# Another order for the first tiles, Pool casts for the weights, and earlier loads of the FFN's first windows

**Trace summary.** The page is one execution under the profiler, slowest core; times in us unless marked ns, Lnnn a source line. Parts: engine busy times, 40 slices in busy tenths (PEclk is TensorE's granted clock), DMA queues, the critical chain, the costliest instruction groups (busy, mean ns, idle before and its releaser), DMA issues.

```text
span 1482.5 us, 29884 instructions; the slowest of 8 cores (1477.5 to 1482.5 us)
## 1 busy us (share of the span) xinstructions
PE 1364.3 (92%) x9447; PEld 816.2 (55%) x9447; DVE 1123.9 (76%) x2029; ACT 869.6 (59%) x1256; POOL 437.3 (29%) x505
## 2 busy tenths in 40 slices
PE   3479999999999766999999999999999999999998
PEld 1134545444444444666666666666666666666653
DVE  4456676778885477788888888888888888888883
ACT  3266777478888585555555555555655555555540
POOL 4122122222220002333333433433333333324335
PEclk9789999999999989999999999999999999999999
DMA  9986899525764531221322223214213312322223
GB/s 280 180 270 224 301 310 304 183 100 176 256 238 163 147 98 16 53 63 44 72 83 48 59 72 73 59 45 100 59 44 88 73 44 61 80 63 59 55 74 86
DMA packets 121466, 177.94 MB, mean 120 GB/s; under 512 B 76452, under 2 KB 76624, under 8 KB 121312
## 3 DMA queue, kind: packets, MB, share of 16 engines
q1 hardware_dynamic: 98576, 97.13, 22.3%
q10 hardware_dynamic: 17792, 61.51, 13.1%
q0 software_dynamic: 4944, 17.39, 6.9%
HBM read 132.94 MB, written 43.07 MB: 119 GB/s over the span
## 4 chain that ended last, share of the span: by engine, by line
PE 58%; DVE 20%; issue 8%; ACT 7%; DMA 3%; DVEq 1%; ACTq 1%; SPq 1%; POOL 1%; POOLq 0%
PE bk L600 20%; PE bk L618 9%; PE bk L620 6%; PE bk L523 5%; PE bk L525 5%; DVE tapA L1080 5%; DVE mx L1099 4%; PE bT L620 3%; PE bk L583 3%; PE bk L584 3%; DVE ro L1147 2%; DVE y L1084 2%; ACT tapA L797 2%; DMA xr<-xin 2%; PE bC L565 2%
## 5 line engine op out<-in xcount | busy, mean ns | idle before, releaser
L600 PE MATMUL bk<-nTw,q 128*128 128x258 bf16 x4096 | 515.7, 276 | 34.3 <-DVE y L1084 26.6
L600 PEld LDWEIGHTS bk<-nTw,q 128*128 128x128 fp8e4 x4096 | 397.6, 98 | 155.3 <-issue 49.0
L797 ACT ACTIVATE tapA<-bk,cb_c,cw_c 128x256 f32<-128x256 f32 x512 | 282.4, 559 | 322.7 <-PE bk L600 300.8
L618 PE MATMUL bk<-q,n2T 128*128 128x512 fp8e4 x1024 | 387.6, 379 | 2.7 <-DVE n2T L1133 2.6
L1080 DVE SCALAR_TENSOR_TENSOR tapA<-bk,cw_c,tapA 128x256 f32<-128x256 f32 x512 | 245.3, 479 | 91.7 <-ACT tapA L797 87.8
L1084 DVE SCALAR_TENSOR_TENSOR y<-bk,cw_c,tapA 128x256 f32<-128x256 f32 x512 | 247.6, 484 | 63.1 <-DVE tapA L1080 22.5
L473 POOL TENSOR_TENSOR qt<-h2a,s2b 128x1024 f32<-128x1024 f32 x64 | 151.7, 2374 | 424.2 <-ACT s2b L918 217.1
L473 POOL TENSOR_TENSOR qt<-h2b,s2b 128x1024 f32<-128x1024 f32 x64 | 152.0, 2386 | 270.7 <-DVE n2T L1133 184.6
L523 PE MATMUL bk<-W1s,xnT 128*128 128x512 bf16 x512 | 197.6, 386 | 15.7 <-ACT W1s L822 13.3
L525 PE MATMUL bk<-W1s,xnT 128*128 128x512 bf16 x512 | 197.0, 385 | 0.0
L620 PE MATMUL bk<-q,n2T 128*128 128x512 fp8e4 x512 | 194.0, 379 | 0.0
(11 more groups left out here) (114 smaller groups left out, 1474.5 us busy)
## 6 DMA issues: line engine op xcount, KB each, us to landing
stg<-fw2t ACTq DMA_DIRECT2D x40, 512.0 KB, 6.7
xr<-xin SPq DMA_DIRECT2D x33, 512.0 KB, 9.3
scr_r<-rt SPq DMA_DIRECT2D x32, 512.0 KB, 4.7
ro<-scr_r SPq DMA_DIRECT2D x32, 512.0 KB, 3.5
ro<-xin POOLq DMA_DIRECT2D x32, 512.0 KB, 5.4
out<-ro SPq DMA_DIRECT2D x32, 512.0 KB, 2.9
q<-fw1t ACTq DMA_DIRECT2D x31, 512.0 KB, 9.7
q<-fw2t ACTq DMA_DIRECT2D x24, 512.0 KB, 10.0
```

The source lines that it names most:

```text
L600: i = e.matmul(bank[:, 0:258], q1[:, kc * HID + hc * 128:kc * HID + (hc + 1) * 128], nTw[:, o:o + 258], start=(kc == 0), stop=(kc == KC - 1))
L618: e.matmul(b0[:, 0:512], lhs, q2[:, hc * D:hc * D + 512], start=(hc == 0), stop=(hc == HC - 1))
L797: e.activation(tapA[:, (k % 3) * WIN:(k % 3 + 1) * WIN], bank[:, 1:1 + WIN], Act.Identity, bias=cbc[:, hc:hc + 1], scale=cwc[:, hc * 3 + 1 ...
```

**Old kernel.**

| | before |
|---|---|
| time, median of 3 runs | 1493.92 us (1491.35 to 1496.22) |
| profiled execution: time | 1484.11 us |
| profiled execution: span of the slowest core (4) | 1482.5 us (cores 1477.5 to 1482.5) |
| TensorE matmul busy | 1364.3 us, 92% |
| VectorE busy | 1123.9 us, 76% |
| ScalarE busy | 869.6 us, 59% |
| Pool busy | 437.3 us, 29% |
| mean granted TensorE clock, core 4 | 0.979 |

**Reference program.**

```
xn  = layernorm(x)                                   # [4, 8192, 1024]
# attention part, on xn as [8, 4096, 1024]
h   = xn @ W1 + b1;  a, g = split(h, 2)
u   = a * sigmoid(g)
w   = softmax(conv_shared_weight)                    # 16 heads, 15 taps
att = depthwise_conv(u, w) @ W2 + b2
# FFN part, on xn as [4, 8192, 1024]
s   = mean(|w1|);  w1q = clip(round(w1 / s), -1, 1) * s     # w2 the same
xq  = clip(round(xn * 127 / max|xn|), -128, 127) * max|xn| / 127
h   = silu(conv3(xq @ w1q.T) + conv_b)
ffn = quantize_rows(h) @ w2q.T
out = x + att + ffn
```

**Change tried.** It reorders the first tiles on SyncE, ScalarE and VectorE; gives the even chunks of W1's second half and all of W2 to Pool for the cast to bf16; uses four instead of two sets of layer-norm columns (`lnc`); starts the mu units one step later, at up to six a step, and the qu units one step earlier; puts the four left-over qu units at FFN steps 7, 11, 15 and 19 instead of eight at 4 to 11; puts the addition of b2 (`dve_r`) ahead of the second clip in even steps; and loads the first two FFN windows at steps 24 and 28.

```diff
-SUM_AT = 18
-QU_FROM = 19
+SUM_AT = 17
+QU_FROM = 18
...
-    if 3 <= p < SUM_AT - 1:
-        i = sum(mu_step(t) for t in range(3, p))
+    if 4 <= p < SUM_AT - 1:
+        i = sum(mu_step(t) for t in range(4, p))
...
-    return {3: 1, 4: 3}.get(p, 5)
+    return {4: 4, 15: 5}.get(p, 5 + p % 2)
...
+LEFT_AT = [7 + 4 * i for i in range(len(LEFT))]
...
     def sp(e):
         sp_x(e, 0)
+        sp_x(e, 1)
         w1_load(e, 0, 0)
-        sp_x(e, 1)
-        w1_load(e, 0, 2)
-        w1_load(e, 0, 4)
         sp_x(e, 2)
-        w1_load(e, 0, 6)
+        for kc in range(2, KC, 2):
+            w1_load(e, 0, kc)
...
-        sp_n(e, 0)
         e.wait_ge(v_f, 1)
         e.dma_start(out=scr_T.rearrange("h (t c) -> t h c", c=143),
                     in_=Zs.rearrange("p (h c) -> p h c", h=NH)).then_inc(d_t1, 16)
         sp_x(e, 4)
-        sp_n(e, 1)
+        sp_n(e, 0)
         for kc in range(4):
             w2_load(e, kc)
+        sp_n(e, 1)
...
+            if p in (24, 28):
+                e.wait_ge(d_z, 16)
+                e.wait_ge(d_n[0], 16 * 3)
+                e.wait_ge(d_n[1], 16 * 3)
+                sp_win(e, (p - 24) // 4)
         e.wait_ge(d_n[0], 16 * 17)
         e.wait_ge(d_n[1], 16 * 16)
-        sp_win(e, 0)
-        sp_win(e, 1)
...
+    def pool_w1(e, kc):
+        e.wait_ge(d_w1[1][kc], 16)
+        e.tensor_copy(W1s[:, kc * E2:(kc + 1) * E2].rearrange("p (h c) -> p h c", h=2)[:, :, 512:1024],
+                      land[KC + kc].rearrange("p (h c) -> p h c", h=2)).then_inc(p_w1, 1)
+
+    def pool_w2(e, kc):
+        e.wait_ge(d_w2[kc], 16)
+        e.tensor_copy(W2s[:, kc * D:(kc + 1) * D], land[kc]).then_inc(p_w2, 1)
...
         pool_rstd(e, 2)
+        for kc in range(0, KC, 2):
+            pool_w1(e, kc)
...
         for p in range(3, NT):
             pool_rstd(e, p)
+            if p in (5, 6):
+                for kc in range(4 * (p - 5), 4 * (p - 4)):
+                    pool_w2(e, kc)
...
-            if is_conv(p):
+            if is_conv(p) and p != SUM_AT:
                 pe_conv(e, p, 0)
...
+            if p == SUM_AT:
+                e.wait_ge(v_qs, 1)
+                pe_conv(e, p, 0)
...
     def act(e):
...
+        act_w1(e, 0, (1,))
         e.wait_ge(v_fs, 1)
         e.activation(fex, fex, Act.Exp).then_inc(a_exp, 1)
         act_xb(e, 0)
-        act_w1(e, 0, (1,))
+        act_w1(e, 0, (3,))
         act_xT(e, 0)
-        act_w1(e, 0, (3,))
+        act_w1(e, 0, (5,))
         act_xb(e, 1)
         act_xT(e, 1)
-        act_w1(e, 0, (5, 7))
+        act_w1(e, 0, (7,))
...
         act_w1(e, 1, (1, 3))
         act_sig(e, 2, 0)
+        act_w1(e, 1, (5, 7))
         act_xb(e, 3)
-        act_w1(e, 1, (5, 7))
...
-            if p == 3:
-                for kc in range(KC):
-                    e.wait_ge(d_w2[kc], 16)
-                    e.activation(W2s[:, kc * D:(kc + 1) * D], land[kc], Act.Copy).then_inc(a_w2, 1)
...
-            if 4 <= k < 4 + len(LEFT):
-                act_bg(e, "qu", LEFT[k - 4])
+            if k in LEFT_AT:
+                act_bg(e, "qu", LEFT[LEFT_AT.index(k)])
...
     def dve(e):
         ln_a(e, 0)
+        dve_b1_parts(e)
         ln_a(e, 1)
-        dve_b1_parts(e)
         dve_filter_shift(e)
+        ln_a(e, 2)
+        dve_w1(e, 0, (0,))
         ln_b(e, 0)
-        dve_w1(e, 0, (0,))
         ln_c(e, 0)
         dve_w1(e, 0, (2,))
         ln_b(e, 1)
-        ln_a(e, 2)
         dve_w1(e, 0, (4, 6))
+        dve_filter(e)
         dve_nT(e, 0)
         ln_c(e, 1)
         dve_glu(e, 0, 0)
         ln_b(e, 2)
         dve_nT(e, 1)
         dve_glu(e, 1, 0)
-        dve_filter(e)
+        ln_a(e, 3)
         ln_c(e, 2)
-        dve_w1(e, 1, (0, 2))
         dve_nT(e, 2)
-        ln_a(e, 3)
+        ln_b(e, 3)
         dve_glu(e, 2, 0)
-        dve_w1(e, 1, (4, 6))
+        ln_c(e, 3)
         ln_a(e, 4)
-        ln_b(e, 3)
         dve_glu(e, 0, 1)
-        ln_c(e, 3)
+        ln_b(e, 4)
         dve_glu(e, 1, 1)
-        ln_b(e, 4)
...
+                if is_w2(p):
+                    dve_r(e, p - 4)
                 for kind, u in units[1:2]:
                     dve_clip(e, kind, u)
-                if is_w2(p):
-                    dve_r(e, p - 4)
```

More of the change, by code:

```diff
@@ L167, in build_nc @@
     brow = sa("brow", [128, 512], BF16)
-    lnc = sa("lnc", [128, 2 * 24])
+    lnc = sa("lnc", [128, 4 * 24])
     ca.close()
@@ L237, in build_nc @@
     a_w1 = sem("a_W1_cast")
-    a_w2 = sem("a_W2_cast")
     a_xb = sem("a_xn_bf16")
@@ L256, in build_nc @@
     v_w1 = sem("v_W1_cast")
+    p_w1 = sem("p_W1_cast")
+    p_w2 = sem("p_W2_cast")
     v_bn = sem("v_stats")
@@ L417, in pool_rstd @@
     def pool_rstd(e, p):
-        c = (p % 2) * 24
+        c = (p % 4) * 24
         v, y, t = lnc[:, c + 14:c + 15], lnc[:, c + 15:c + 16], lnc[:, c + 16:c + 17]
@@ L500, in w1_cast_wait @@
         if kc % 2 == 0:
-            e.wait_ge(v_w1, 4 * s + kc // 2 + 1)
+            e.wait_ge(p_w1 if s else v_w1, kc // 2 + 1)
         else:
@@ L580, in pe_w2 @@
             if t == 0:
-                e.wait_ge(a_w2, j + 1)
+                e.wait_ge(p_w2, j + 1)
             lhs = convT[:, j * WIN + (t % 2) * 128:j * WIN + (t % 2 + 1) * 128]
@@ L655, in pe @@
                 e.wait_ge(v_sp, 1)
-                e.wait_ge(a_cT, 4 * ((SUM_AT - 2) // 2))
+                e.wait_ge(a_cT, 4 * ((SUM_AT - 3) // 2))
                 for k3 in range(3):
@@ L728, in act_mu @@
         if n == 0:
-            e.wait_ge(v_w1, KC)
+            e.wait_ge(p_w1, KC // 2)
             e.wait_ge(a_w1, KC)
@@ L735, in act_mu @@
             if m == NU - KEPT + 1:
-                e.wait_ge(a_w2, KC)
+                e.wait_ge(p_w2, KC)
             if m < NU + 4:
@@ L905, in act @@
                 act_A(e, k)
-            if 4 <= k < 4 + len(LEFT):
-                act_bg(e, "qu", LEFT[k - 4])
-            if k == 4 + len(LEFT):
+            if k in LEFT_AT:
+                act_bg(e, "qu", LEFT[LEFT_AT.index(k)])
+            if k == LEFT_AT[-1] + 2:
                 act_bg_fin(e, NU - 1)
@@ L1223, in dve @@
                 dve_taps(e, k)
-            if 4 <= k < 4 + len(LEFT):
-                dve_clip(e, "qu", LEFT[k - 4])
+            if k in LEFT_AT:
+                dve_clip(e, "qu", LEFT[LEFT_AT.index(k)])
             if k == 4:
```

**Forecast.** The attention stage was taken as mostly bound by TensorE, except its start, where TensorE waited for a W1 cast on ScalarE. Gains of 16 + 7 + 8 + 4 - 3 = 32 us gave 1462 us, range 1442 to 1481.

**Outcome.** Change in run time: -1.6%.

The changed kernel takes 1469.83 us (median of 4 runs, 1469.42 to 1471.89) against 1494.39 us of the kernel before in the same comparison: ratio 0.984, 95% interval 0.9821 to 0.9859. That is 24.6 us less. On a second chip, where the experiments ran, it is 1466.3 us against 1488.8 us, ratio 0.9849 (0.982 to 0.9877), 22.4 us less.

The account below looks back on a forecast made before the run.

Parts of the forecast that it names:

- 16 us for the first tiles: Attention start: most of TensorE's 13.3 us W1-cast wait, some of its 3.5 us gate-product wait, a little from sooner clock recovery.
- 4 us for the b2 addition: Projection's 6.5 us wait in four tile pairs falls partly, with the addition ahead of a clip: 4 us over seven pairs.
- -3, with the fuller tile 18: Charge of 3 us: mean-of-weights pass at up to six units a tile instead of five, and four units moved to tile 18.
- 7 + 8: FFN start: 7 us from loading its first window at tile 24, 8 us from moving four left-over units and spreading four.
- The way to about 1500 us: Denser weight loads delay ScalarE, then TensorE, 3 to 4 us in each of twelve tiles; scales' sum late; slower: chance 0.04.

**Why the prediction was right, and where it was not.**

The forecast was 1462 us with a range of 1442 to 1481 us; 1469.8 us was measured, inside the range. The direction and most of the mechanisms were right. The forecast gain of 32 us was 7 to 10 us too large (24.6 us were measured on one chip, 22.4 us on another). Most of that is one term, 16 us for the first tiles; the other is 4 us for the b2 addition. On the second chip the two kernels compare as follows, in one profiled execution each, as means over the eight cores, in us; the gated products, 66 in all, two for each tile, serve as marks:

| stretch | before | changed | gained | forecast |
|---|---|---|---|---|
| first tiles, to the tenth gated product | 115.0 | 108.3 | 6.7 | 16 |
| pass over the FFN weights for their means, to the 32nd | 143.8 | 147.0 | -3.2 | -3, with the fuller tile 18 |
| rest of the attention stage, to the last | 227.9 | 225.8 | 2.1 | 4 |
| behind it, the FFN | 995.1 | 981.4 | 13.7 | 7 + 8 |

**The main cause of the measured gain is the start of the FFN:** 13.7 of the 19.3 us in this table (16.8 of 20.9 us when the slowest core of each is compared). Two things make it up. The first FFN window is loaded eight tiles ahead, so TensorE's 7.7 us wait for it (8.2 us on that chip) is gone: with these loads alone the part behind the last gated product fell from 995.1 to 987.4 us, which is 7.7 us where 7 us were forecast, and the kernel gained 9.9 us. And ScalarE has four spread units of weight rounding there in place of eight in a row: with them added, together with the other schedule of the units and the earlier b2 addition, that part took 979.8 us, 7.6 us less where 8 us were forecast. Together that is 15.3 us; with the new order of the first tiles as well it is 13.7 us, and why that order makes the FFN's part up to 2 us longer stays open. A part of the gain is clock: TensorE was granted 0.69 at 520 to 540 us before and 1.00 after. The forecast had no term for the clock there, and no run sets it apart from the rest.

**The step that was too large: 16 us for the first tiles.** The forecast said that most of TensorE's 13.3 us wait for a W1 cast would go, by casting ahead of tile 3's copy and computing the filter earlier, with "the transfers don't shrink, so not more". The wait went, and so did the 3.5 us wait for the gate product, but an 11.3 us one took their place, for the bf16 copy of tile 3: VectorE waited 14.8 us until the store of tile 0 freed a buffer. That store was ready at 33 us and issued at 42.7 us, since SyncE was held for 12.1 us by the issue of tile 4's load in front of it, behind the filter's store. The three profiles with the new start have the tenth gated product at 104.9 to 108.3 us, the three with the old one at 113.6 to 117.2 us: about 9 us (means over the cores), and the new order with Pool's casts alone gained 9.1 us. The clock did recover sooner, as forecast: 27 us at half clock in the first 130 us in place of 33 us. With the store of tile 0 put first the wait vanished, and one of 13.5 us for the load of tile 6 came up. A wait named in the list was counted as removed without asking which transfer would be the next to be late. That this stretch is bound by transfers, above all by the filter's store, through which the busy DMA engines moved 30 to 80 GB/s for 12 us in either kernel, is the likely reading, but no run shortens that store.

**The b2 addition ahead of the clip: 4 us were forecast, and it gave about 1 us at most.** Between 310 and 480 us TensorE's wait for the addition fell from 7.0 to 3.8 us on core 4. But the ten tiles there (from the 42nd to the 62nd of the 66 gated products) took 134.9 us in place of 135.4 us, and with the new order of the first tiles and Pool's casts alone, which leaves the addition where it was, they took 134.9 us as well. The addition still stands behind VectorE's 2 us of normalization, and the waits for the gated product and the convolution's copy rose from 0.3 to 2.6 us beside it.

**The cost of 3 us for the denser mean pass and the fuller tile 18 was about right.** The pass over the FFN weights (tiles 5 to 15) took 143.8 us on every core of before, with five units a tile. With up to six it took 145.9 us at the least and 147.0 us in the mean, and the same (146.9 us) in a kernel with the order of the first tiles as before. On the core that lost most, ScalarE waited 16.1 us for weight loads between 180 and 260 us and TensorE idled 5.2 us there. The fuller tile 18 showed no cost: the stretch with it, from the 32nd to the 42nd gated product, became 1.4 us shorter. The way to about 1500 us, 3 to 4 us in each of twelve tiles, did not come: it was about 0.3 us in each.

**The terms did not add.** The new order of the first tiles with Pool's casts gained 9.1 us alone, all the rest of the change (units, windows, b2 addition) 19.7 us alone, and both together 22.4 us. Most of the gap is in the first tiles: the tenth gated product came 8.4 us earlier with the first alone, 3.3 us with the rest alone, whose mean pass begins one tile later, and 6.7 us with both. That both relieve the same transfers there is a reading of this, and no run tests it. The forecast had no term for the later beginning of the mean pass.

**A loss that was no part of the forecast.** In the profiled execution that was compared first, cores 4 to 7 were granted less than full clock in the mean pass. The same stretch on a core of either die, core 0 and then core 6 (the granted clock is the third number from the end of a row, the busy time of TensorE and its matmuls the third and fourth from its start):

```profile
100.00:130.00 30.00, 29.68 (x220) 14.64 (x218) 19.80 (x35) 20.82 (x36) 6.78 (x23) 1.00 0.77 259
130.00:140.00 10.00, 10.00 (x69) 4.82 (x67) 7.30 (x13) 6.37 (x13) 2.69 (x9) 1.00 1.00 345
```

```profile
130.00:140.00 10.00, 10.00 (x61) 4.72 (x59) 8.02 (x16) 6.63 (x13) 2.50 (x8) 0.84 1.01 345
132.00:138.00 6.00, 6.00 (x29) 2.72 (x28) 4.84 (x9) 3.04 (x7) 0.58 (x1) 0.81 1.00 317
```

The last gated product came at 477.4 us on core 0 and at 487.3 us on core 6. As means, it came 9.0 us earlier than before on cores 0 to 3, and 0.8 us earlier on cores 4 to 7: nearly all that the attention stage had gained was lost on that die, and the slowest core is the metric. In all four timed executions there the mean granted clock was lower on that die: 0.977 to 0.985 on cores 4 to 7, 0.985 to 0.991 on cores 0 to 3. On another chip the profiled execution of the same kernel had no such stretch on any core.

**What to carry to other kernels.**

When a wait is taken away at a place where the DMA engines are full, ask which transfer is late next before counting it: reordering the queues here named another wait. Whether fewer or larger packets would shorten the stretch was not run. Look at the time that an issue itself takes, too: what stands behind it in the same engine's program waits as well. Where one stage hands over to the next, look at what the next stage's first instruction needs and load it a few tiles ahead, and spread left-over work of a second engine over the steps in which it has slack: that gave 14 of 19 us here. Work moved into a stage whose transfers are 0.93 busy or more is not free, even if the engine that does it has room: it cost 2.1 us on every core here, and up to 5.7 us on some. To find where a gain is lost, compare the time of the n-th instance of one instruction before and after, over all cores.

**What the runs showed of the hardware that was not expected.**

- On one die of one chip the granted clock fell to 0.81 in six stretches of the dense mean pass, about 27 us apart (two tiles), on all four cores nearly at once, while the other die stayed at 1.00. This is neither of the two levels 1.2 and 2.4 GHz. The Trainium skill, page "TensorE: Matmul & The Clock Gate", section Seeing it yourself, tells of a peak-current limiter that takes a whole die to 13/16 of the clock (0.8125) once three of its cores run dense matmuls, and holds it while the load lasts. The level and the whole die agree for these six stretches, while two later ones of 7.3 and 4.5 us are on cores 6 and 7 alone. That it holds does not agree, as here it came and went, and six profiles of all eight cores on another chip show none of it.
- Two chips of the same kind differ: the kernel before took 1494.4 us on one and 1489 us on the other, the changed one 1469.8 and 1466.3 us.
- The handover between the stages ran partly at half clock: on core 4 the granted clock of 520 to 540 us rose from 0.69 to 1.00 with the change, while TensorE's busy time there rose only from 11.55 to 12.58 of 20 us.
- Storing and loading rows of nearly one size differ: the filter's store to DRAM in rows of 286 bytes moved 34 GB/s while it ran alone (46 to 54 us of before), and its load back in rows of 284 bytes ran in a stretch of 205 GB/s (66 to 70 us).
- The issue of a 512 KB load on SyncE took 12.1 us in the changed kernel, behind the filter's store, where most such issues took 0.4 to 2 us. Stores behind it in SyncE's program were late by it.
